# A transformer layer on one core: K's rotation moves to the end of GpSimd's step

## The diff under test

GpSimd's four products and two sums for K's rotation move from among the feed-forward work to the end of its list. K's high parts on ScalarE move from unit 15 to places (0, 3) and (1, 1) of the next step, and K's low part on GpSimd moves into the next step, between the two halves of the final sum (`finish`). For the first sequence, whose rotation VectorE does, the places stay as they were. A part of GpSimd's list is reordered besides.

```diff
-                def finish():
+                def finish(n):
                     s = b.plus(-2)
                     if s.active():
-                        for n in range(2):
-                            pool.wait_ge(gated, s.count(2, n + 1))
-                            ...
+                        pool.wait_ge(gated, s.count(2, n + 1))
+                        t = gate[:, 2 * n:2 * n + 2, :]
+                        nc.gpsimd.tensor_tensor(t, t, y[par][:, 2 * n:2 * n + 2, :], ALU.add).then_inc(out_done, 1)
...
-                finish()
+                finish(0)
+                low_parts(b.plus(1), 1)
+                finish(1)
+                low_a(0)
                 add_bu()
-                low_a(0)
                 low_a(1)
...
-                rope_mults(0, 0)
-                rope_mults(0, 1)
-                rope_sums(0)
+                rope_mults(b.plus(2), 0, 0)
+                rope_mults(b.plus(2), 0, 1)
+                rope_sums(b.plus(2), 0)
                 difference(0)
                 difference(1)
                 low_f(0, 0)
                 low_f(0, 1)
-                rope_mults(1, 0)
                 low_r(0)
-                rope_mults(1, 1)
+                scales(b.plus(3), 0, ln1_stat, ln1_scale, ve1, mean1, rs1, nm1)
+                low_r(1)
                 square(0)
-                low_r(1)
-                scales(b.plus(3), 0, ln1_stat, ln1_scale, ve1, mean1, rs1, nm1)
-                low_parts(0)
+                low_parts(b.plus(2), 0)
                 square(1)
                 low_f(1, 0)
                 low_f(1, 1)
+                rope_mults(b.plus(2), 1, 0)
+                rope_mults(b.plus(2), 1, 1)
+                rope_sums(b.plus(2), 1)
                 scales(b.plus(3), 1, ln1_stat, ln1_scale, ve1, mean1, rs1, nm1)
-                rope_sums(1)
-                low_parts(1)
...
-                          (14, 0): [(high_f, 1, 1)], (14, 3): [(tanh, 1)],
-                          (15, 1): [(high, 1, 1)], (15, 3): [(high, 1, 0)]}
+                          (14, 0): [(high_f, 1, 1)], (14, 3): [(tanh, 1)]}
+                if first(b.plus(2)):
+                    extras[15, 1], extras[15, 3] = [(high, b.plus(2), 1, 1)], [(high, b.plus(2), 1, 0)]
+                elif not first(b.plus(1)):
+                    extras[0, 3], extras[1, 1] = [(high, b.plus(1), 1, 1)], [(high, b.plus(1), 1, 0)]
```

More of the change, by code:

```diff
@@ L388, in step @@
             def step(b, par):
-                def finish():
+                def finish(n):
                     s = b.plus(-2)
                     if s.active():
-                        for n in range(2):
-                            pool.wait_ge(gated, s.count(2, n + 1))
-                            t = gate[:, 2 * n:2 * n + 2, :]
-                            nc.gpsimd.tensor_tensor(t, t, y[par][:, 2 * n:2 * n + 2, :], ALU.add).then_inc(out_done, 1)
+                        pool.wait_ge(gated, s.count(2, n + 1))
+                        t = gate[:, 2 * n:2 * n + 2, :]
+                        nc.gpsimd.tensor_tensor(t, t, y[par][:, 2 * n:2 * n + 2, :], ALU.add).then_inc(out_done, 1)
                 def add_bu():
@@ L403, in add_bu, with rope_mults @@
                                                 .to_broadcast([P, TC, C]), ALU.add).then_inc(bu_added, 1)
-                def rope_mults(t, r):
-                    s = b.plus(2)
+                def rope_mults(s, t, r):
                     if s.active() and not first(s):
@@ L423, in rope_mults, with rope_sums @@
                                                     ALU.mult).then_inc(rope_step, 1)
-                def rope_sums(t):
-                    s = b.plus(2)
+                def rope_sums(s, t):
                     if s.active() and not first(s):
@@ L433, in rope_sums, with low_parts @@
                                                 ALU.subtract).then_inc(rope_step, 1)
-                def low_parts(t):
-                    s = b.plus(2)
+                def low_parts(s, t):
                     if s.active() and not first(s):
@@ L581, in qk_evac, with high @@
                                              ACT.Copy).then_inc(qk_done, 1)
-                def high(t, r):
-                    s = b.plus(2)
+                def high(s, t, r):
                     if s.active():
@@ L640, in step @@
                           (8, 3): [(yT_evac, 1)], (9, 3): [(qk_evac, 1, 0)], (10, 0): [(high_f, 0, 0)],
-                          (10, 1): [(high_f, 0, 1)], (11, 1): [(high, 0, 1)], (11, 2): [(high, 0, 0)], (10, 3): [(qk_evac, 1, 1)],
+                          (10, 1): [(high_f, 0, 1)], (11, 1): [(high, b.plus(2), 0, 1)], (11, 2): [(high, b.plus(2), 0, 0)], (10, 3): [(qk_evac, 1, 1)],
                           (11, 0): [(high_r, 0)], (11, 3): [(relu, 0)], (12, 0): [(high_r, 1)],
                           (12, 3): [(relu, 1)], (13, 1): [(high_f, 1, 0)], (13, 3): [(tanh, 0)],
-                          (14, 0): [(high_f, 1, 1)], (14, 3): [(tanh, 1)],
-                          (15, 1): [(high, 1, 1)], (15, 3): [(high, 1, 0)]}
+                          (14, 0): [(high_f, 1, 1)], (14, 3): [(tanh, 1)]}
[3 more added lines that the diff above has]
+                    extras[0, 3], extras[1, 1] = [(high, b.plus(1), 1, 1)], [(high, b.plus(1), 1, 0)]
                 for u in range(UNITS):
```

## The program it belongs to

```python
def attn(x):                                  # x is layer-normed
    q, k, v = rope(x @ Wq.T), rope(x @ Wk.T), x @ Wv.T        # 16 heads of 16 channels
    # rope: re = xe*cos - xo*sin ; im = xe*sin + xo*cos
    att = softmax(einsum('bhqd,bhkd->bhqk', q, k) / sqrt(16))
    return (att @ v) @ Wu.T + bu

def ffn(x):                                   # x is layer-normed; x_prev is x one token earlier
    xr = mu_r * x + (1 - mu_r) * x_prev
    xk = mu_k * x + (1 - mu_k) * x_prev
    return sigmoid(xr @ W_r.T) * (square(relu(xk @ W_k.T)) @ W_v.T)

x = x + attn(layernorm(x))
x = x + ffn(layernorm(x))
```

## Where the time went without the edit

| what | before |
|---|---|
| time, median of 3 runs (lowest to highest) | 2344.21 us (2334.54 to 2346.26) |
| the profiled execution's own time | 2337.8 us |
| its span in the profile | 2336.0 us |
| TensorE matmul busy (PE) | 2151.0 us, 92% |
| VectorE busy (DVE) | 2072.3 us, 89% |
| ScalarE busy (ACT) | 1647.4 us, 71% |
| GpSimd busy (POOL) | 1405.7 us, 60% |
| mean granted TensorE clock | 0.971 |

### Profiler output for the unedited kernel

The page is one execution under the profiler, slowest core; times in us unless marked ns, Lnnn a source line. Parts: engine busy times, 40 slices in busy tenths (PEclk is TensorE's granted clock), DMA queues, the critical chain, the costliest instruction groups (busy, mean ns, idle before and its releaser), DMA issues.

```text
span 2336.0 us, 39602 instructions
## 1 busy us (share of the span) xinstructions
PE 2151.0 (92%) x13084; PEld 1103.6 (47%) x13084; DVE 2072.3 (89%) x3982; ACT 1647.4 (71%) x3137; POOL 1405.7 (60%) x1184
## 2 busy tenths in 40 slices
PE   5999999999999999999999999999999999999984
PEld 4444444544444444444444444444444444444443
DVE  5889989999999999999999999998999999998872
ACT  2467777777777777777777777777777777777662
POOL 5337756566766566765556776655676655676234
PEclk7789999999999999999999999999999999999987
DMA  6434445544445544345553444554444555434410
GB/s 153 108 92 103 103 93 125 128 103 100 96 89 127 126 114 100 92 98 112 126 126 99 98 103 89 126 127 104 98 97 90 126 126 111 99 97 93 97 29 23
DMA packets 133466, 242.09 MB, mean 104 GB/s; under 512 B 24848, under 2 KB 79760, under 8 KB 120976
## 3 DMA queue, kind: packets, MB, share of 16 engines
q1 hardware_dynamic: 133264, 239.56, 45.6%
HBM read 136.71 MB, written 83.89 MB: 94 GB/s over the span
## 4 chain that ended last, share of the span: by engine, by line
PE 35%; DVE 24%; POOL 17%; issue 11%; ACT 5%; SPq 5%; DMA 3%; DVEq 0%; POOLq 0%; ACTq 0%
PE d_ps L956 15%; DVE mx L695 12%; PE st_ps L894 10%; PE pv_ps L926 5%; POOL f_lo L469 3%; PE s_ps L912 3%; DVE sums L719 2%; SPq L318 2%; POOL rope_t L419 2%; POOL parts L413 2%; ACT probs L654 2%; SPq L329 2%; PE d_ps L950 2%; DMA q_st<-mparts 2%; POOL r_lo L455 2%
## 5 line engine op out<-in xcount | busy, mean ns | idle before, releaser
L654 ACT ACTIVATE probs<-st_ps 128x512 f32<-128x512 f32 x2048 | 1152.9, 595 | 515.3 <-PE st_ps L894 492.1
L695 DVE TENSOR_REDUCE mx<-s_ps 128x1 f32<-128x512 f32 x2048 | 1328.7, 677 | 175.7 <-PE s_ps L912 172.6
L894 PE MATMUL st_ps<-q_st,k_st 50*128 50x512 f32 x2048 | 810.7, 462 | 53.4 <-ACT probs L654 35.8
L912 PE MATMUL s_ps<-k_st,q_st 48*128 48x512 f32 x2048 | 831.3, 470 | 18.2 <-DMA k_st<-parts_scratch 7.9
L894 PEld LDWEIGHTS st_ps<-q_st,k_st 50*128 50x128 f32 x2048 | 327.4, 187 | 682.8 <-ACT probs L654 454.1
L926 PE MATMUL pv_ps<-probs,v_ext 128*32 128x512 f32 x4096 | 555.5, 615 | 0.2 <-ACT probs L654 0.2
L477 POOL TENSOR_TENSOR rs<-ve,mhalf 128x2 f32<-128x2 f32 x128 | 89.7, 700 | 497.3 <-DVE mean L761 497.3
L912 PEld LDWEIGHTS s_ps<-k_st,q_st 48*128 48x128 f32 x2048 | 332.7, 188 | 58.3 <-DVE mx L695 48.9
L469 POOL TENSOR_TENSOR f_lo<-yn,f_hi 128x512 fp32r<-128x512 f32 x128 | 174.3, 1380 | 88.5 <-ACT f_hi L622 88.5
L462 POOL TENSOR_TENSOR f_lo<-attnT,f_hi 128x512 fp32r<-128x512 f32 x64 | 87.2, 1363 | 181.0 <-ACT f_hi L610 181.0
L926 PEld LDWEIGHTS pv_ps<-probs,v_ext 128*32 128x32 f32 x4096 | 81.5, 109 | 180.7 <-issue 178.7
(11 more groups left out here) (116 smaller groups left out, 3961.8 us busy)
## 6 DMA issues: line engine op xcount, KB each, us to landing
parts_scratch<-parts SPq DMA_DIRECT2D x64, 1024.0 KB, 4.7
q_st<-parts_scratch SPq DMA_DIRECT2D x128, 256.0 KB, 5.4
k_st<-parts_scratch SPq DMA_DIRECT2D x128, 256.0 KB, 6.2
xn<-in_L_attn_x_dram SPq DMA_DIRECT2D x32, 512.0 KB, 9.2
q_st<-parts_scratch SPq DMA_DIRECT2D x128, 128.0 KB, 6.9
k_st<-parts_scratch SPq DMA_DIRECT2D x128, 128.0 KB, 7.1
attnT<-attn SPq DMA_DIRECT2D x512, 32.0 KB, 2.0
y<-in_L_attn_x_dram SPq DMA_DIRECT2D x32, 512.0 KB, 6.5
```

The lines of the kernel that those rows point to most:

```text
L654: nc.scalar.activation(probs[:, u % SLOTS, j, :], st_ps[:, n % 2, :], ACT.Exp, scale=float(D) ** -0.5).then_inc(exp_done, 1)
L695: nc.vector.tensor_reduce(mx[:, col:col + 1], s_ps[:, ring_bank(n), :], AX.X, ALU.max).then_inc(max_done, 1)
L894: nc.tensor.matmul(st_ps[:, n % 2, :], k_st[par][row:row + SROWS + MROWS, slot, c * P:(c + 1) * P], q_st[par][row:row + SROWS + MROWS, slo ...
L912: nc.tensor.matmul(s_ps[:, ring_bank(n), :], q_st[at][row:row + SROWS, slot, qc * P:(qc + 1) * P], k_st[at][row:row + SROWS, slot, :], sta ...
```

## Measured

New time over old: 0.974, so faster.

The kernel takes 2281.99 us (median of the runs) where the kernel before took 2343.53 us beside it: a ratio of 0.974, 95% interval 0.9705 to 0.9773, so about 61 us less. One of its four runs, at a granted clock of 0.178, took 9585 us and does not count in the ratio. The profiled execution took 2281.66 us (span 2279.9 us), 56.1 us less than the one before. The forecast was 2306 us.

A forecast was written before the change was run, and what follows sets the result against it. Two waits for GpSimd hold up each step, with VectorE the next limit: 1.4 us times 30 is 42 us, less 4 us for ScalarE's copies, so 2344 less 38 is 2306 us, range 2270 to 2342 us.

The forecast's parts named there:

- TensorE waits for r's low part: At R's multiplication: 34.0 us in 30 waits behind K's four GpSimd products; removing it gives about 1.0 to 1.1 us a step.
- ScalarE's wait before K's high parts: Near the step's end, until K's rotation sums are done: 50.9 us in about 30 waits; removal gives about 0.3 us a step.
- VectorE is the next limit: Neither wait pays in full: VectorE is busy 3.03 of 4 us around r's wait, 3.71 of 4 around K's high parts.
- 1.4 us a step, 42 us in all: Gain from both waits, r's 1.0 to 1.1 us and K's about 0.3 us a step, times 30.
- 4 us for ScalarE's copies in the next step: Early in the step: 1.25 us of copies on a busy ScalarE, taken as a 4 us loss in all.
- The way to a slower kernel: Unit 3: K's 1 MB store, about 4 us later, delays attn's moves; 75 us lost, about 2381 us; slower: chance 0.10.

## Afterwards

### Why the prediction was right in direction and short in size

Forecast were 38 us less, measured are about 61. The main cause of the 61 us: GpSimd's late results no longer hold up TensorE and ScalarE, so VectorE, the nearly full engine behind them, is idle for 212.5 us and not 263.7 (51 of the 56 us between the two profiles), and its own operations do not get longer in sum. In a usual step that is 1.69 us less idle time and 0.03 us less busy time. That its operations do not get longer was not forecast, and other orders of the same work show that it was luck.

- *TensorE waits for r's low part because four products of K stand in GpSimd's list ahead of it.* Right: the wait went from 34.0 to 0.6 us. Taken away alone, by moving the last two of the products, it cut VectorE's idle time by 1.24 us a step, a little over the forecast 1.0 to 1.1; but VectorE's operations got 0.64 us longer, and the step only 0.60 us shorter.
- *ScalarE's wait before K's high parts is worth only about 0.3 us of its 1.7.* The size held roughly: with K's parts moved alone, idle time fell by 0.43 us a step and the kernel took 13 us less (ratio 0.9945). The 1.7 us was a wrong mean, though: one of the 30 waits took 13.9 us, some 77 us into the run, and the other 29 share 37 us, 1.3 us each.
- *VectorE is the next limit.* Right, and the base of the sum: in the change it is busy for all of the 4 us around R's first product, where TensorE had waited for r and VectorE had been busy for 3.03 of 4 us.
- *1.4 us a step, 42 us in all.* This is the step that failed, in size. The two terms, 1.0 to 1.1 us for r and 0.3 for K's parts, came out at 1.24 and 0.43 us of idle time where each was taken away alone, and at 1.69 us together; the step is 1.72 us shorter. By stretches, TensorE's way from the first product of the feed-forward's key (FK) to the first of R, the product with W_r, is 1.53 us shorter (9.65 to 8.12), 0.27 is saved from there to the feed-forward's output product O and 0.39 from O to the projection V, while 0.40 is lost between V and the projection Q and 0.07 between the projection K and FK. The sum also counted waits alone and took VectorE's instructions as fixed. They are not: the second token shift of a step took 1.84 us where it ran beside GpSimd's subtraction and 0.74 us in the change. Moving only the last two of the products behind r's low parts removes that wait as well, but makes VectorE's instructions 20 us longer in all (2324.58 us); with K's sums besides put ahead of the layer norm's scales, both waits shrink in place and VectorE's instructions are 30 us longer (2313.2 us). The change with only its first two products put back early had neither wait left and took 2311.63 us, with VectorE busy 35.8 us longer than in the change. So the missing term came to nearly nothing in the change by luck.
- *4 us for ScalarE's copies in the next step.* The way from V's first product to Q's is 0.40 us longer, about 12 us over 30 steps, but the end of the step gained as much (0.39 us from O to V), so no net loss shows. It was the same with K's parts moved alone. What of it the copies cost by themselves was not measured.
- *The way to a slower kernel: K's store, leaving later, in the way of the moves of attn (the attention's output), 2.5 us a step.* It did not come about: ScalarE's waits for attn grew only from 9.6 to 14.2 us in all, the longest 8.5 before and 7.4 after.

That VectorE's summed busy time, and not the one shift, is what the step pays is borne out by two runs together: an extra GpSimd operation lengthened the shift from 0.74 to 1.48 us and the time stayed (ratio 0.9749 against 0.9739), as the next product got shorter by as much; putting two products back raised the sum and the time with it. Four groups of VectorE's operations carry nearly all of the differences: the shift for r, the small `ve` and `mean` operations of the layer norm, and the product that normalises the attention's output. From the kernel before to the change the shift became 31.7 us shorter and the other three together 32.0 us longer. Putting two products back lengthened the shift by 31.6 us, `mean` by 12.2 and `ve` by 1.9, and shortened the normalising product by 5.5.

Left open is the start: 1.72 us over some 31 steps is 53 of the profile's 56 us, and about 3 us come from outside the usual steps. The granted clock differs there (0.96 before and 1.00 after between 100 and 300 us); what that is worth was not measured. The other 5 of the 61 us are the distance of the profiled executions from the medians.

### What to carry to other kernels

A wait that a helper engine causes on the suppliers of a nearly full engine was worth about what that engine's idle time beside it allowed; read that from a window of the stretch, and check the mean of a wait against its longest. When moving work of GpSimd, look not only at what waits for its results but at which VectorE operations it will run beside: two orders without either wait differed by 27 us. Compare idle time (span less busy time) and the busy time of the same instructions apart; a group whose mean changes though its shape does not may be waiting inside.

### What the runs showed of the hardware

Some VectorE operations between SBUF tiles, when they begin together with a long GpSimd operation or during it, end with it or shortly behind it: the 128x512 shift took 1.84 us (0.55 us past the end of GpSimd's 1.28 us subtraction) against 0.74 us, and even the 128x2 `ve` operation took 1.19 us against 0.17. In the kernel before, all 54 shifts that began so ended 0.5 to 0.6 us behind GpSimd. Such waits count as busy time in the profile.

Not every VectorE operation pays: the row maxima, which read PSUM (the memory that TensorE writes its results to), took 0.64 to 0.69 us in every kernel here, and the transposes 0.69 to 0.72 us, whatever GpSimd did beside them.

The waits do not add up one by one: the shift lengthened by 0.74 us made the next product shorter by 0.74 us, because that one would have waited for GpSimd in any case.
